# W_proj products part by part over four tiles, and the first expert group ahead of the last feed-forward steps

## The chip, the cores and the metric

The kernel runs on one core of a Trainium2 chip. The core has a matrix engine (PE, TensorE), a vector engine (DVE), a scalar engine (ACT), a general engine (POOL, GpSimd) and a queue that issues transfers (SP). Each engine works through its own instruction list in order, and semaphores order them against one another. The metric is device time in microseconds (us) of one execution.

## The reference, cut to what matters

The input is x, 8 sequences of 1024 rows of 128 numbers: 8192 rows, or 64 tiles of 128 rows. A layer with gated attention comes first. After it, on each row (h is the output of the attention):

```python
x = x + h
m = rms_norm(x)
y = jnp.square(jax.nn.relu(m @ W_fc)) @ W_proj      # W_fc 128x512, W_proj 512x128
x1 = x0 + (x + y)                                   # x0: the kernel's input
t = layernorm(x1)
logits = t @ gate_w.T                               # 8 experts, the best two are taken
expert_out = silu(t @ expert_w.T + expert_b)        # all 8 experts
out = x1 + sum_of_two(expert_out * weight) @ combine_w.T
```

## The kernel before

The kernel is several programs, one behind the other. Those before the last do the attention, about 1970 us of the span. The last one, which the change touches, does the feed-forward part and the experts. It works on 16 groups of four tiles (`NG = 16`, `GRP = 4`), so one instruction often covers 128 partitions by 512 numbers.

**Feed-forward part.** The helper `groups(eng, body, lag, n)` calls `body(g, k)` for g = 0 to n + lag - 1 on each engine; k is the parity of g and chooses one of two buffers. The first and last calls are written out, and those between stand in a hardware loop. In step g an engine works on several groups at once, each at another stage:

- SP loads group g (the input and the attention's result, 256 KB each, L1411 and L1413), stores x1 of group g - 4 (L1416) and t of group g - 5 (L1419). The load of group g waits on `xs_sum`, that is, until DVE has added up the buffer of group g - 2 (L1570).
- POOL squares the loaded group (L1451), takes two small powers (L1454 of group g, L1458 of group g - 3), and takes the low half of t of group g - 4 (L1462).
- PE, in this order: the W_proj products of group g - 3 (L1676), those with W_fc of group g - 2 (L1684 to L1686, four parts of three), the transposes of the normed group g - 1 (L1691), the transposes of t of group g - 4 (L1697), and the logits of group g - 5 (L1703).
- ACT: for group g - 2 the relu (L1626) and the square (L1623) of each of the four W_fc parts, then one copy of the transposes of group g - 1 (L1634) and two of those of t (L1639, L1640).
- DVE, in this order: L1527 (low half of the transposed norm, g - 2), L1531 (the norm's product, g - 1), L1536 (t = (x1 - mean) * rt, g - 4, four instructions), L1542 and L1544 (sum of squares, g), L1557 (x1 of group g - 3, which waits for the W_proj products and frees their bank), the moments (L1560 to L1568), L1570 (`xs_sum`), L1573 (logits of g - 5).

The W_proj products of a group are 16 matmuls over four tiles t and four parts j of the hidden width. They stand tile by tile behind one wait for all four squares.

**Routing and experts.** `shift(i)` (L1499, L1500), `expo(i)` (an exponential on ACT, L1614) and `route(i)` (L1506 to L1520, some twenty DVE instructions) turn logits into two weights for each row. Part 0 is groups 0 and 1: `shift(0)` stands in step 16 on DVE and `route(0)` in step 18. Part 1 is all other groups: `shift(1)` comes behind the last step, `route(1)` behind the reductions of expert group 0. A second list of steps then does the experts for each group: SP loads t (L1429) and x1 (L1432), PE multiplies (L1736 to L1739, 32 matmuls of 512 columns a group), ACT applies silu (L1658), POOL multiplies by the weights (L1474, once a tile), DVE adds up the eight experts (L1597, once a tile), and PE transposes (L1716) and combines (L1723); DVE adds x1 (L1588).

Of the kernel before, what the change touches and what calls it, by code (L numbers as in the profile page):

```python
# [21 lines left out]
ALU = mybir.AluOpType  # L22
# [6 lines left out]
P = 128  # L29
# [41 lines left out]
def delta_moe(nc, x, Wq, Wk, Wv, Wb, Wa, A_log, dt_bias, Wg, o_norm_w, Wo, W_fc, W_proj,  # L71
# [14 lines left out]
    with ExitStack() as ctx:  # L86
# [1278 lines left out]
        def within(g):  # L1365
            return inside(g, NG)

        GW = GRP * P
        EW = NE * P
# [4 lines left out]
        with ExitStack() as c3:  # L1374
# [31 lines left out]
            @b3.sync  # L1406
            def _(sp):
                def body(g, k):
                    if within(g):
                        wait(sp, sem("xs_sum"), g - 1)  # L1410
                        sp.dma_start(t4(xg[k]), x_t[bass.ds(g * GW, GW), :].rearrange("(t p) d -> p t d", p=P)  # L1411
                                     ).then_inc(sem(f"m_in{k}"), 16)
                        sp.dma_start(t4(xpg[k]), gsl(xp_d, g)).then_inc(sem(f"m_in{k}"), 16)  # L1413
                    if within(g - 4):
                        sp.wait_ge(sem("m_x1"), g - 3)
                        sp.dma_start(gsl(x1_d, g - 4), t4(x1g[k])).then_inc(sem(f"x1_out{k}"), 16)  # L1416
                    if within(g - 5):
                        sp.wait_ge(sem("m_split"), g - 4)
                        sp.dma_start(gsl(tT_d, g - 5), t4(tTs[1 - k])).then_inc(sem(f"tT_out{1 - k}"), 16)  # L1419
                groups(sp, body, 5, NG)  # L1420

                def body(g, k):
                    if within(g):
                        if isinstance(g, int) and g < 3:
                            for n in ("tT_out", "x1_out"):
                                for p in ((k,) if g < 2 else (0, 1)):
                                    sp.wait_ge(sem(f"{n}{p}"), 16 if g < 2 else 8 * NG)
                        wait(sp, sem("e_hp"), 2 * GRP * (g - 1))
                        sp.dma_start(t4(tT4[k]), gsl(tT_d, g)).then_inc(sem(f"e_tT{k}"), 16)  # L1429
                    wait(sp, sem("e_ot"), g - 1)  # L1430
                    if within(g):
                        sp.dma_start(t4(x14[k]), gsl(x1_d, g)).then_inc(sem(f"e_x1{k}"), 16)  # L1432
                    if within(g - 2):
                        sp.dma_start(out_t[bass.ds((g - 2) * GW, GW), :].rearrange("(t p) d -> p t d", p=P), t4(ot4[k])
                                     ).then_inc(sem(f"o_out{k}"), 16)
                groups(sp, body, 2, NG)
                for n in ("o_out0", "o_out1"):
                    sp.wait_ge(sem(n), 8 * NG)

            @b3.gpsimd  # L1440
            def _(pool):
# [5 lines left out]
                def body(g, k):  # L1447
# [11 lines left out]
                    if within(g - 4):  # L1459
# [3 lines left out]
                                         ).then_inc(sem("m_split"), 1)  # L1463
                groups(pool, body, 5, NG)

                def body(g, k):
                    if isinstance(g, int) and g * GRP in (PARTS[0][0], PARTS[1][0]):
                        pool.wait_ge(sem("e_wt"), 1 if g == 0 else 2)

                    for j in range(GRP):  # L1470
# [6 lines left out]
                                         .broadcast_to([P, NE, P]), ALU.mult).then_inc(sem("e_wtd"), 1)  # L1477
                groups(pool, body, 0, NG)

            @b3.vector  # L1480
            def _(dve):
# [40 lines left out]
                def body(g, k):  # L1522
# [9 lines left out]
                    if within(g - 4):  # L1532
                        dve.wait_ge(sem("m_r3"), g - 3)
                        wait(dve, sem("m_tTp"), g - 4)
                        for j in range(GRP):
                            ins = v.tensor_scalar(tg[:, j * P:j * P + P], x1g[k][:, j * P:j * P + P], mean[k][:, j:j + 1],  # L1536
                                                  rt[k][:, j:j + 1], ALU.subtract, ALU.mult)
                        ins.then_inc(sem("m_t"), 1)
# [69 lines left out]
            def _(act):  # L1608
# [7 lines left out]
                def body(g, k):  # L1616
# [24 lines left out]
                    if isinstance(g, int) and g == NG + 1:  # L1641
                        expo(0)
                groups(act, body, 5, NG)
                expo(1)

# [4 lines left out]

                def body(g, k):
                    if within(g):
# [9 lines left out]
                    elif within(g - 1):  # L1662
                        mix_out(g - 1)
                groups(act, body, 1, NG)

            @b3.tensor
            def _(pe):
                mm = nc.tensor.matmul

                def body(g, k):  # L1670
                    if within(g - 3):
                        pe.wait_ge(sem("m_h2"), NF * (g - 2))
                        wait(pe, sem("m_x1"), g - 3)
                        for t in range(GRP):
                            for j in range(NF):
                                ins = mm(bank[6][:, t * P:t * P + P], h2[:, j * GW + t * P:j * GW + (t + 1) * P], wpj[:, j, :],  # L1676
                                         start=(j == 0), stop=(j == NF - 1))
                        ins.then_inc(sem("m_pj"), 1)
# [20 lines left out]
                    if within(g - 5):  # L1699
# [5 lines left out]
                        ins.then_inc(sem("m_lgp"), 1)  # L1705
                groups(pe, body, 5, NG)
                pe.wait_ge(sem("m_relu"), NF * NG)
                pe.wait_ge(sem("m_mTl"), NG)
                pe.wait_ge(sem("m_x1"), NG)

# [15 lines left out]

                def body(g, k):
                    if within(g):
                        pe.wait_ge(sem(f"e_tT{k}"), 8 * (g - k) + 16)
                        for j in range(GRP):  # L1730
                            t = g * GRP + j
# [12 lines left out]
                    elif within(g - 1):  # L1744
                        mixed(g - 1, 1 - k)
                        combine(g - 1)
                groups(pe, body, 1, NG)

# [28 lines left out]
```

## Time and profile before

| | us |
|---|---|
| median of three runs | 2316.41 (2315.86 to 2317.76) |
| profiled execution, own time | 2318.02 |
| its span, first to last instruction | 2316.0 |
| PE busy | 2143.3 (93%) |
| DVE busy | 1845.5 (80%) |
| ACT busy | 1592.9 (69%) |
| POOL busy | 1543.1 (67%) |

An engine's busy time over the whole span says little about the last program, which has 346 us of it. What bounds a stage is read from its own stretch: which engine has no idle time there, or which wait ends last. The granted clock is that of PE; 1.00 is 2.4 GHz, 0.50 is 1.2 GHz. In a row of the order of time the columns are start, duration, engine, line, operation, output and input, count, and in brackets the idle time before it and what ended that. A matmul of 128x128 in full precision (f32) leaves two records, so 16 of them are x32. Neighbouring rows overlap by an instruction's tail, so what one group costs is read from start to start.

### The profile page before, as it was taken

What the parts mean: (1) busy time and instruction counts of PE and PEld (TensorE: products, weight loads), DVE (VectorE), ACT (ScalarE), POOL (GpSimd) and SP (SyncE); (2) the same over time, 40 slices, a digit from 0 to 9 for tenths busy, and PEclk for the clock granted to TensorE, in tenths of its full rate; (3) what the DMA queues carried; (4) which work ended last, traced back from release to release, by engine and by line L of the source; (5) the groups of instructions that cost most, each with busy time, mean ns of one, the idle gap of its engine ahead of it and who ended that gap; (6) DMA issues with size and microseconds to landing.
All of it is one profiled execution on the core that took longest, in us unless ns stands there. A gap on an engine that the chain in (4) does not pass through costs nothing. (4 is left out here: it accounts for less than half of the span.)

```text
span 2316.0 us, 70000 instructions
## 1 busy us (share of the span) xinstructions
PE 2143.3 (93%) x24470; PEld 1827.5 (79%) x24470; DVE 1845.5 (80%) x3815; ACT 1592.9 (69%) x3210; POOL 1543.1 (67%) x1042
## 2 busy tenths in 40 slices
PE   6289999999999999999999999999999997688698
PEld 6168888888888888888888888888888886576354
DVE  7658888888888888888888888888888885577798
ACT  2467777777777777777777777777777773466375
POOL 5467677777777777766777777776777773344497
PEclk9989999999999999999999999999999999799799
DMA  6010000000000000000000000000000000333132
GB/s 204 29 33 14 26 25 25 25 25 27 30 30 26 25 25 25 25 25 25 25 25 25 25 25 25 25 25 25 25 25 25 25 27 7 87 109 87 53 88 86
DMA packets 117090, 88.93 MB, mean 38 GB/s; under 512 B 6602, under 2 KB 108114, under 8 KB 117043
## 3 DMA queue, kind: packets, MB, share of 16 engines
q1 hardware_dynamic: 108434, 84.12, 11.9%
q10 hardware_dynamic: 8448, 4.20, 0.6%
q8 instruction: 26, 0.43, 0.1%
q14 instruction: 22, 0.17, 0.0%
q0 software_dynamic: 160, 0.02, 0.0%
HBM read 67.07 MB, written 21.23 MB: 38 GB/s over the span
## 5 line engine op out<-in xcount | busy, mean ns | idle before, releaser
L672 PE MATMUL bank<-arena 128*128 128x128 f32 x7168 | 898.1, 273 | 1.8 <-ACT arena L917 1.5
L672 PEld LDWEIGHTS bank<-arena 128*128 128x128 f32 x7168 | 801.9, 178 | 26.1 <-ACT arena L1006 1.7
L905 ACT ACTIVATE arena<-bank 128x512 f32<-128x512 f32 (+1 forms) x768 | 447.1, 600 | 247.8 <-PE bank L672 164.8
L905 ACT ACTIVATE arena<-bank,wun 128x512 f32<-128x512 f32 x512 | 338.2, 689 | 41.5 <-PE bank L683 37.0
L1336 POOL TENSOR_TENSOR arena<-bI,arena 128x1024 f32<-128x1024 f32 x64 | 152.0, 2375 | 225.7 <-DVE arena L1220 225.7
L691 PE MATMUL bank<-arena 128*128 128x64 f16 x5632 | 248.7, 193 | 20.0 <-DVE arena L1207 12.4
L691 PEld LDWEIGHTS bank<-arena 128*128 128x128 f16 x5632 | 217.1, 98 | 57.1 <-DVE arena L1207 47.8
L700 PE MATMUL bank<-ident,arena 128*128 128x128 f32 x1536 | 226.2, 277 | 13.2 <-DVE arena L1182 6.3
L700 PEld LDWEIGHTS bank<-ident,arena 128*128 128x128 f32 x1536 | 178.6, 143 | 39.6 <-DVE arena L1182 6.5
L1323 POOL TENSOR_TENSOR rsc<-rsc,mhalf 128x8 f32<-128x8 f32 x64 | 104.7, 1636 | 152.2 <-DVE rsc L1177 152.2
L1280 POOL TENSOR_TENSOR arena<-arena,maskbd 128x512 f16<-128x512 f16 x128 | 147.9, 1156 | 86.0 <-ACT arena L990 86.0
L1151 DVE SCALAR_TENSOR_TENSOR arena<-arena,cur,bank 128x128 f32<-128x128 f32 x512 | 143.6, 343 | 50.2 <-PE bank L672 45.0
L913 ACT CAST arena<-bank 128x512 f16<-128x512 f32 x256 | 149.7, 586 | 42.2 <-PE bank L691 38.6
L1142 DVE SCALAR_TENSOR_TENSOR arena<-arena,cur,bank 128x128 f32<-128x128 f32 x512 | 143.7, 343 | 29.4 <-PE bank L672 29.4
L995 ACT CAST Tp<-bank 128x64 f16<-128x64 f32 x384 | 82.7, 215 | 116.9 <-PE bank L736 106.3
L917 ACT CAST arena<-bank 32x256 f16<-32x256 f32 (+1 forms) x320 | 130.1, 407 | 32.6 <-PE bank L691 27.0
L1220 DVE TENSOR_TENSOR_SCAN arena<-alb,bI 128x1024 f32<-128x1024 f32 x64 | 146.2, 2285 | 6.1 <-POOL bI L1299 3.6
L1209 DVE TENSOR_TENSOR arena<-bank,mask 128x512 f16<-128x512 f32 x128 | 88.5, 692 | 75.5 <-PE bank L691 75.5
L1102 DVE SCALAR_TENSOR_TENSOR arena<-bank,cur,arena 128x128 f32<-128x128 f32 x512 | 143.4, 343 | 2.9 <-PE bank L672 0.3
L1474 POOL TENSOR_TENSOR arena<-arena 128x1024 f32<-128x1024 f32 x64 | 120.1, 1905 | 35.9 <-ACT arena L1658 19.7
L1306 POOL TENSOR_TENSOR rk<-ksum,mhalf 128x8 f32<-128x8 f32 x64 | 104.7, 1636 | 53.2 <-DVE ksum L1119 53.2
L1318 POOL TENSOR_TENSOR arena<-arena 128x1024 f32<-128x1024 f32 x64 | 121.2, 1893 | 26.5 <-DVE arena L1142 26.5
(284 smaller groups left out, 5175.5 us busy)
## 6 DMA issues: line engine op xcount, KB each, us to landing
alb<-scratch_al SPq DMA_DIRECT2D x64, 512.0 KB, 3.8
arena<-in_L_attn_x SPq DMA_DIRECT2D x8, 512.0 KB, 3.8
scratch_hT<-arena ACTq DMA_DIRECT2D x16, 256.0 KB, 7.2
hT<-scratch_hT SPq DMA_DIRECT2D x64, 64.0 KB, 3.5
xt<-in_L_attn_x SPq DMA_DIRECT2D x64, 64.0 KB, 1.7
scratch_xp<-xpt SPq DMA_DIRECT2D x64, 64.0 KB, 1.6
arena<-in_L_attn_x SPq DMA_DIRECT2D x16, 256.0 KB, 2.9
arena<-scratch_xp SPq DMA_DIRECT2D x16, 256.0 KB, 3.4
```

The lines of the kernel that those rows point to most:

```text
L672: ins = mm(ps(name, f)[:, j * P:j * P + P], lhs(h), rhs(h), start=(j == 0), stop=(j == HH - 1), skip_group_check=True)
L691: ins = mm(o[:, h * HP:(h + 1) * HP].rearrange("p (g c) -> p g c", c=BLK << lv), col(lhs)(h), halves(col(rhs)(h), lv, part), start=(h == 0 ...
L700: ins = nc.tensor.transpose(ps(name, f)[:, j * P:j * P + P], col(src)(h), ident[:])
L905: a_.activation(hh(dst, f), ps(name, f), func, scale=scale).then_inc(read(name), 1)
L913: ins = a_.copy(halves(dst, lv, part), src.rearrange("p (q c) -> p q c", c=s))
L917: ins = a_.copy(hv(dst)[rows, :, 2 * s * g + s * part:2 * s * g + s * (part + 1)], src.rearrange("p (h c) -> p h c", h=H)[rows, :, g * s:( ...
L1102: ins = v.scalar_tensor_tensor(hv(Rb)[:, h, :], ps("KS", f)[:, j * P:j * P + P], cur[q][:, 2 * H + h:2 * H + h + 1], hv(vbuf[q])[:, h, :], ...
L1142: ins = v.scalar_tensor_tensor(hv(Ob)[:, h, :], hv(Ob)[:, h, :], cur[q][:, H + h:H + h + 1], ps("PD", f)[:, j * P:j * P + P], ALU.mult, AL ...
L1151: ins = v.scalar_tensor_tensor(hv(St)[:, h, :], hv(St)[:, h, :], cur[q][:, 3 * H + h:3 * H + h + 1], ps("SU", f)[:, j * P:j * P + P], ALU. ...
L1220: v.tensor_tensor_scan(Eb, alb[:], bI[:], 0.0, ALU.mult, ALU.add).then_inc(sem("scan"), 1)
L1280: g.tensor_tensor(h4(hh(Nbd, f)), h4(hh(Nhi[p], f)), bcm(maskbd), ALU.mult).then_inc(sem("Nbd"), 1)
L1336: g.tensor_tensor(N32, bI[:], Eb, ALU.subtract).then_inc(sem("Ebn"), 1)
```

## The change

W_proj: the loops over tile and part are exchanged. Part j of all four tiles is multiplied as soon as square j is there, in four batches of four matmuls with one wait each. All 16 now form one accumulation in the bank. The weights that PE loads are the same 16.

The second move is an order. `drain` puts expert group 0 on PE, ACT and POOL ahead of their step 19 of the feed-forward part (`NG + 3`), and `rest` does the other groups behind it. SP issues the loads of t of groups 0 and 1 in step 16, where they stood behind the last store, and waits for all stores before the first load of x1. DVE keeps its order. Beside that, L1536 becomes a `scalar_tensor_tensor`, whose second factor is one number a row, broadcast along it.

```diff
+        def drain(eng, body, lag, last_body):
+            def with_last(g, k):
+                if isinstance(g, int) and g == NG + 3:
+                    last_body(0, 0)
+                body(g, k)
+            groups(eng, with_last, lag, NG)
+
+        def rest(eng, body, lag):
+            for g in range(1, 4):
+                body(g, g % 2)
+            with eng.Fori(4, NG - 3, 2) as g0:
+                body(g0, 0)
+                body(g0 + 1, 1)
+            for g in range(NG - 2, NG + lag):
+                body(g, g % 2)
...
@@ SP
+                    if isinstance(g, int) and g == NG:
+                        for p in range(2):
+                            sp.wait_ge(sem(f"tT_out{p}"), 16)
+                            sp.dma_start(t4(tT4[p]), gsl(tT_d, p)).then_inc(sem(f"e_tT{p}"), 16)
                 groups(sp, body, 5, NG)
+                for n in ("tT_out0", "tT_out1", "x1_out0", "x1_out1"):
+                    sp.wait_ge(sem(n), 8 * NG)
...
@@ POOL
-                groups(pool, body, 5, NG)
-
-                def body(g, k):
+                def expert(g, k):
...
-                groups(pool, body, 0, NG)
+                drain(pool, body, 5, expert)
+                rest(pool, expert, 0)
...
@@ DVE
-                            ins = v.tensor_scalar(tg[:, j * P:j * P + P], x1g[k][:, j * P:j * P + P], mean[k][:, j:j + 1],
-                                                  rt[k][:, j:j + 1], ALU.subtract, ALU.mult)
+                            ins = v.scalar_tensor_tensor(tg[:, j * P:j * P + P], x1g[k][:, j * P:j * P + P], mean[k][:, j:j + 1],
+                                                         rt[k][:, j:j + 1].broadcast_to([P, P]), ALU.subtract, ALU.mult)
...
@@ ACT
-                groups(act, body, 5, NG)
-                expo(1)
...
-                groups(act, body, 1, NG)
+                drain(act, body, 5, expert)
+                expo(1)
+                rest(act, expert, 1)
...
@@ PE
-                        pe.wait_ge(sem("m_h2"), NF * (g - 2))
                         wait(pe, sem("m_x1"), g - 3)
-                        for t in range(GRP):
-                            for j in range(NF):
+                        for j in range(NF):
+                            pe.wait_ge(sem("m_h2"), NF * (g - 3) + j + 1)
+                            for t in range(GRP):
                                 ins = mm(bank[6][:, t * P:t * P + P], h2[:, j * GW + t * P:j * GW + (t + 1) * P], wpj[:, j, :],
-                                         start=(j == 0), stop=(j == NF - 1))
+                                         start=(j == 0 and t == 0), stop=(j == NF - 1 and t == GRP - 1), skip_group_check=True)
...
-                groups(pe, body, 5, NG)
-                pe.wait_ge(sem("m_relu"), NF * NG)
-                pe.wait_ge(sem("m_mTl"), NG)
-                pe.wait_ge(sem("m_x1"), NG)
...
+                        if isinstance(g, int) and g == 0:
+                            pe.wait_ge(sem("m_relu"), NF * NG)
+                            pe.wait_ge(sem("m_mTl"), NG)
...
-                groups(pe, body, 1, NG)
+                drain(pe, body, 5, expert)
+                pe.wait_ge(sem("m_x1"), NG)
+                rest(pe, expert, 1)
```

In the lists below a semaphore can carry the name that its number had in an earlier program: `zp` is `m_h2` (the squares), `w_in` is `m_x1`. First the last W_proj products on PE, before:

```order
L1703 MATMUL bank<-gwT,arena 128x8 [waits crow_ready,mom]
L1703 MATMUL bank<-gwT,arena 128x8 x3
L1676 MATMUL bank<-wpj,arena 128x128 [waits w_in,zp]
L1676 MATMUL bank<-wpj,arena 128x128 x15
L1697 MATMUL bank<-ident,arena 128x128 [waits mom,w_high]
```

The same place in the changed kernel, where L1697 is now the W_proj product and L1718 the transpose of t:

```order
L1724 MATMUL bank<-gwT,arena 128x8 x3
L1697 MATMUL bank<-wpj,arena 128x128 [waits zp,w_in]
L1697 MATMUL bank<-wpj,arena 128x128 x3
L1697 MATMUL bank<-wpj,arena 128x128 [waits zp]
L1697 MATMUL bank<-wpj,arena 128x128 x3
L1697 MATMUL bank<-wpj,arena 128x128 [waits zp]
L1697 MATMUL bank<-wpj,arena 128x128 x3
L1697 MATMUL bank<-wpj,arena 128x128 [waits zp]
L1697 MATMUL bank<-wpj,arena 128x128 x3
L1718 MATMUL bank<-ident,arena 128x128 [waits mom,w_high]
```

One wait in front of sixteen matmuls has become four, each in front of four. Next, PE from its last W_proj products to the first expert products (L1736), before:

```order
L1676 MATMUL bank<-wpj,arena 128x128 x16
L1697 MATMUL bank<-ident,arena 128x128 x4
L1703 MATMUL bank<-gwT,arena 128x8 x4
L1697 MATMUL bank<-ident,arena 128x128 x4
L1703 MATMUL bank<-gwT,arena 128x8 x8
L1736 MATMUL bank<-ewh,arena 128x512
```

and in the changed kernel, where the first four expert rows (L1757 to L1760) stand for the eight alike of group 0:

```order
L1697 MATMUL bank<-wpj,arena 128x128 x16
L1718 MATMUL bank<-ident,arena 128x128 x4
L1724 MATMUL bank<-gwT,arena 128x8 x4
L1757 MATMUL bank<-ewh,arena 128x512
L1758 MATMUL bank<-ewl,arena 128x512
L1759 MATMUL bank<-ewh,arena 128x512
L1760 MATMUL bank<-bpart,pick 128x512
...
L1718 MATMUL bank<-ident,arena 128x128 x4
L1724 MATMUL bank<-gwT,arena 128x8 x8
```

The 32 expert matmuls of group 0 stand ahead of the transposes of t of group 15 and of the logits of groups 14 and 15. Last, POOL, where L1483 takes the low half of t and L1494 multiplies by the weights, in the changed kernel:

```order
L1479 TENSOR_TENSOR arena<-arena,mhalf 128x4
L1483 TENSOR_TENSOR arena<-arena 128x4x128
L1494 TENSOR_TENSOR arena<-arena 128x1024 x4
L1483 TENSOR_TENSOR arena<-arena 128x4x128
L1494 TENSOR_TENSOR arena<-arena 128x1024 x12
```

Before, the last two of L1483's predecessor stood next to one another, and all products by the weights behind them; now four of these come in between.

## Rows read from the trace of the kernel before

**Rows 1.** Stretch; busy PE, PEld, DVE, ACT, POOL (count); granted clock, DMA share, GB/s

```profile
1978.00:2137.00 159.00, 136.66 (x927) 110.90 (x928) 113.54 (x333) 96.05 (x174) 68.66 (x59) 0.92 0.33 94
...
2192.00:2300.00 108.00, 108.00 (x563) 59.57 (x562) 103.67 (x65) 75.94 (x115) 93.17 (x50) 0.98 0.31 90
```

**Rows 2.** PE in order of time: one step, and two other W_proj groups

```profile
1997.12 5.47 PE L1676 MATMUL bank<-wpj,arena 128*128 128x128 f32 x32 [2.27 <-ACT arena L1623]
...
2058.70 5.46 PE L1676 MATMUL bank<-wpj,arena 128*128 128x128 f32 x32 [1.12 <-ACT arena L1623]
...
2096.96 3.84 PE L1676 MATMUL bank<-wpj,arena 128*128 128x128 f32 x32 [1.05 <-ACT arena L1623]
...
2100.64 0.38 PE L1684 MATMUL bank<-arena,wfh 128*128 128x512 f16 x1
...
2103.23 0.60 PE L1691 MATMUL bank<-ident,arena 128*128 128x128 f32 x4
...
2104.10 0.96 PE L1703 MATMUL bank<-gwT,arena 128*128 128x8 f32 x8
...
2106.11 3.84 PE L1676 MATMUL bank<-wpj,arena 128*128 128x128 f32 x32 [1.05 <-ACT arena L1623]
```

**Rows 3.** ACT in order of time: start of a step's relus, and the copy behind the squares

```profile
2101.49 1.33 ACT L1626 ACTIVATE arena<-bank,wun 128x512 f32<-128x512 f32 x2 [3.12 <-PE bank L1686]
...
2105.94 0.59 ACT L1634 CAST arena<-bank 128x512 f16<-128x512 f32 x1
```

**Rows 4.** The load loop: SP, POOL and DVE in order of time

```profile
1995.11 0.38 SPq L1411 DMA_DIRECT2D arena<-in_L_attn_x  x1
...
2087.32 0.41 SPq L1411 DMA_DIRECT2D arena<-in_L_attn_x  x1
...
2091.15 1.04 POOL L1451 TENSOR_TENSOR arena<-arena 128x512 f32<-128x512 f32 x1 [0.47 <-DMA arena<-scratch_xp]
...
2096.35 0.39 SPq L1411 DMA_DIRECT2D arena<-in_L_attn_x  x1
...
2106.55 0.38 SPq L1411 DMA_DIRECT2D arena<-in_L_attn_x  x1
...
2112.86 0.69 DVE L1557 TENSOR_TENSOR arena<-arena,bank 128x512 f32<-128x512 f32 x1
```

**Rows 5.** All 16 transfers of L1413: time from issue to landing

```profile
DMA to landing us min/median/max: 3.0/3.4/4.6
```

**Rows 6.** The transition, in order of time

```profile
2137.40 0.69 DVE L1557 TENSOR_TENSOR arena<-arena,bank 128x512 f32<-128x512 f32 x1 [4.10 <-PE bank L1676]
...
2145.32 1.11 DVE L1536 TENSOR_SCALAR arena<-arena 128x128 f32<-128x128 f32 x4
...
2147.39 1.71 PE L1703 MATMUL bank<-gwT,arena 128*128 128x8 f32 x8
...
2152.24 0.62 DVE L1500 TENSOR_TENSOR arena<-arena 128x448 f32<-128x448 f32 x1
...
2153.49 1.28 ACT L1658 ACT_TABLE_LOAD   x1
...
2157.86 1.90 POOL L1474 TENSOR_TENSOR arena<-arena 128x1024 f32<-128x1024 f32 x1 [7.93 <-ACT arena L1658]
...
2159.79 1.94 DVE L1597 TENSOR_REDUCE arena<-arena 128x128 f32<-128x1024 f32 x1 [6.93 <-POOL arena L1474]
...
2162.46 5.66 DVE L1597 TENSOR_REDUCE arena<-arena 128x128 f32<-128x1024 f32 x3 [0.73 <-POOL arena L1474]
```

**Rows 7.** DVE beside POOL: the same or like instructions, short and held

```profile
L376 DVE SCALAR_TENSOR_TENSOR arena<-arena x6: 692/692/2371, 79.3 to 85.3; 128x512 f32<-128x512 f32 x6
...
80.25 2.33 POOL L297 TENSOR_TENSOR arena<-arena,bpart 33x1024 f32<-33x1024 f32 x1
...
2173.03 1.55 DVE L1514 TENSOR_TENSOR arena<-arena 128x448 f32<-128x448 f32 x1
...
2177.89 0.62 DVE L1514 TENSOR_TENSOR arena<-arena 128x448 f32<-128x448 f32 x1
```

More of the change, by code:

```diff
@@ L1419, in body @@
                         sp.dma_start(gsl(tT_d, g - 5), t4(tTs[1 - k])).then_inc(sem(f"tT_out{1 - k}"), 16)
+                    if isinstance(g, int) and g == NG:
+                        for p in range(2):
+                            sp.wait_ge(sem(f"tT_out{p}"), 16)
+                            sp.dma_start(t4(tT4[p]), gsl(tT_d, p)).then_inc(sem(f"e_tT{p}"), 16)
                 groups(sp, body, 5, NG)
+                for n in ("tT_out0", "tT_out1", "x1_out0", "x1_out1"):
+                    sp.wait_ge(sem(n), 8 * NG)
                 def body(g, k):
                     if within(g):
[L1424 to L1429, printed above, removed]
+                        if not isinstance(g, int) or g > 1:
+                            wait(sp, sem("e_hp"), 2 * GRP * (g - 1))
+                            sp.dma_start(t4(tT4[k]), gsl(tT_d, g)).then_inc(sem(f"e_tT{k}"), 16)
                     wait(sp, sem("e_ot"), g - 1)
@@ L1649, in mix_out, with expert @@
                     a_.copy(mixT, bank[5][:, :]).then_inc(sem("e_mT"), 1)
-                def body(g, k):
+                def expert(g, k):
                     if within(g):
@@ L1725, in combine, with expert @@
                     ins.then_inc(sem("e_op"), 1)
-                def body(g, k):
+                def expert(g, k):
                     if within(g):
                         pe.wait_ge(sem(f"e_tT{k}"), 8 * (g - k) + 16)
+                        if isinstance(g, int) and g == 0:
+                            pe.wait_ge(sem("m_relu"), NF * NG)
+                            pe.wait_ge(sem("m_mTl"), NG)
                         for j in range(GRP):
```

## The prediction

> **What bounds the kernel now.** I first read the busy times of the stretches of the last program [rows 1]. In the feed-forward stretch PE is busy 136.7 of 159 us and DVE 113.5, with a clock of 0.92: nobody is full, so waits set the time. In the expert stretch PE is busy all of 108 us and DVE 103.7. Next the order of time of one step on PE [rows 2]. The reader is to see two things. The W_proj group starts every 9.15 us (2096.96, 2106.11), and ahead of it PE stands idle for 1.05 us, waiting for ACT's squares. And some of these groups take 5.46 us in place of 3.84: there are five (2 start and end the list), where the clock falls to half for part of the group, after an idle time. Chained, a step is: W_proj 3.68 (2096.96 to 2100.64), the first W_fc part 0.81 until the relu at 2101.49, ACT's eight instructions 4.45 until 2105.94, where the last of them overlaps into the wait [rows 2, 3]. That is the loop that W_proj closes: all sixteen products wait for the last square, and the next relu waits for all sixteen.
>
> Then I looked for the next loop beneath it, on SP, POOL and DVE [rows 4]. The load of a group is issued at 2087.32; its second half lands and POOL squares at 2091.15; DVE goes on through the sums, x1, the moments and `xs_sum`; the next load is issued at 2096.35. This is 9.03 us, with no wait in it but for the transfer. Once it was 10.20 (2096.35 to 2106.55). The transfer takes 3.0 to 4.6 us from issue to landing, 3.4 in the median [rows 5]. So the loop that the change cuts has a neighbour that is hardly shorter.
>
> Last the transition [rows 6]. x1 of group 15 starts at X = 2137.40. The first expert reduction starts 22.4 us later, at 2159.79, after 6.93 us of idle time on DVE, and the fourth ends at 2168.12, X + 30.7. From there DVE works nearly without pause to the end, so what the transition saves reaches the end of the span.
>
> **Term 1: steps with loads.** PE's own work in a step at full clock is 2096.96 to 2104.10 and 0.96 for the logits: 8.10 us. With W_proj in four batches the first three are done while ACT still squares; behind the last square come only four matmuls (a quarter of 3.68, 0.92). ACT's loop becomes 4.45 + 0.92 + 0.81 + small gaps, 6.3 us, below PE's 8.10. The weights loaded and the matmuls are as many as before; three more waits a group on semaphores that are mostly up already I cost at nothing (the idle ahead of W_proj covers them; a tenth of a us each would be 4 us over all). Neither loop gets to run, since loads come every 9.03 at best: I take 9.2, the loop seen with 0.2 for the median landing. Load 4 is issued at 1995.11 and load 14 at 2096.35: 101.2 us for ten intervals. They become 92. The last one stays at 10.2. Gain 9.2.
>
> **Term 2: steps behind the last load.** Before, from load 15 at 2106.55 to X: 30.85. After: x1 of group 12 starts 6.3 after the load (2112.86), takes 0.7 and lets W_proj of group 13 go; two PE steps follow, 8.1 and 7.7 (the second without L1691), and W_proj of group 15, 3.9. Together 26.7. Gain 4.1.
>
> **Term 3: the clock.** A group at part half clock costs 1.62 us more (5.46 against 3.84). Before, each of the five added all of it, 8.1 us, which is inside the 101.2. After, such a step has 8.10 + 1.62 = 9.72 of PE work, 0.5 above the load's 9.2. PE still idles about 1 us a step, now until x1 frees its bank, so I leave half the chance that they all stay: a loss of 1.3. Terms 1 to 3: 12.0.
>
> **Term 4: the transition.** DVE's part up to t of group 15 is not touched: `route(0)` ends at 2145.32, X + 7.9, and L1536 takes 1.11. PE can start expert group 0 at X + 1.2 (its transposes and logits come first), as its t was loaded long ago; 32 matmuls at 0.216 (2100.64 to 2103.23 is twelve) are 6.9, to X + 8.1, so they fill time in which PE did nothing and stay out of the way of the transposes. They also keep the clock up. Before, the logits took 1.71 where they take 0.96 at full clock, twice, and the transposes about 0.5 more: of the 5.8 us from the end of L1536 to L1500 (2152.24) 3.8 remain. ACT loads two more tables, 1.28 each [rows 6], the one while it waits for expert products, the other while it waits for `shift(1)`; if that cover went they would cost 2.6. SP's two early loads (about 0.5 each to issue) stand behind all loads that anyone waits for. POOL's four products (1.90 each) start at X + 8.0, when `route(0)` is done, and the low half of t of group 15 comes 7.6 us later; behind it wait only its store and the loads of x1, not needed before the residual of group 0, some 20 us on.
>
> So POOL is busy from X + 8.0 to X + 15.6, exactly beside L1536 and L1500. The rows show what that does: a two-input DVE instruction that takes 0.69 took 2.37 while a POOL product of 2.33 ran, and L1514 took 1.55 beside POOL and 0.62 without [rows 7]. The new form of L1536 is of the kind that was held (L376, both tensors in SBUF). I take two holds of 1.9 less what overlaps, 3.6 us: L1500 then ends at X + 9.0 + 3.8 + 3.6 + 0.6 = X + 17.0, less 0.6 as `shift(1)`'s reduction can run meanwhile. First reduction at X + 16.4, 6.0 earlier; the gap of 0.73 ahead of the second [rows 6] is gone too, since all four products are ready: 6.7. In `route(1)` POOL is now idle for the larger part; L1514 alone lost 0.93 there (1.55 against 0.62) [rows 7], and I take 1.3 for it and the others. Term 4: 8.0. Bounds: no hold at all 6.7 + 3.6 + 1.3 = 11.6; four holds of 1.9 and no gain in `route(1)`, 2.7.
>
> The Trainium skill, page "SBUF — State Buffer", section "Who interferes with whom", says that a DVE instruction with two SBUF inputs contends with a GpSimd instruction that reads SBUF, and that the later one blocks until the first ends. It speaks against the exchange of L1536, which by this rule brings nothing. By the rule the sum is 12.0 + 8.0; if the new form ran free of POOL it would be 12.0 + 9.9. Rows 7 agree with the rule.
>
> **Sum.** 20.0 us. The profiled execution's 2318.02 becomes 2298.0. It lies 1.6 above the median of the runs; against the median I predict 2296.4.
>
> **The rivals.**
> - *PE becomes the bound of the loaded steps* (the load loop shrinks). Then ten steps fall to 8.10, and 11 us more are gained: 2285. For it: PE's 8.10 is the next bound. Against it: the transfer has never landed under 3.0, which makes the loop 8.8 [rows 5]. Chance 0.07.
> - *The feed-forward part gives little*: the loads collide with stores as in the loop of 10.20, or the clock falls in every step (9.72). Ten intervals of 9.9 give 2, the tail 1: with term 4 it is 11, 2305. For it: 4.6 as the longest landing, and PE goes on idling. Chance 0.2.
> - *The transition gives back*: POOL's products hold t of group 15 and `shift(1)` four times, or ACT's table loads lose their cover. Term 4 is 0 to 3: 2303. Chance 0.09.
> - *Slower: the clock stays at half.* Waits now cut W_proj into pieces. If PE ran a whole step at 1.2 GHz it would be 16.2 us against 9.7 before, 15 steps 97 us more. It decides where the mean step passes 9.7 + 8.0/15 = 10.2, that is 2.1 us of lost clock a step, more than one part-slow group in each. For a case at 11 us a step: 2316 + 15 x 1.3 - 8 = 2328. Against it: PE has less idle time than before, not more, and from 2062 on no group was slow. Chance 0.04. The Trainium skill, page "TensorE: Matmul & The Clock Gate", section "A second HAM failure mode: psum-queue depth-cycling", tells of a kernel that idles briefly between groups of matmuls and whose clock therefore swings; the five rows of 5.46 show a mild form.
> - *The exchange does nothing*, as some other wait stands where the squares did, and only term 4 comes: 2308. x1 freeing the bank is such a wait; I count it in the load loop. Chance 0.02.
>
> **How the numbers follow.** The forecast case has the other 0.58, and by the bounds of its terms (landing 3.0 or 3.7, zero to ten slow groups, two or so holds) it spans 2290 to 2302. To leave out no more than 2 in 10 I reach to the cases above it: 2288 to 2306. Faster or slower than by 0.2% (4.6 us) is what a measurement of this kernel can tell. All cases but one lie 8 us or more below 2316.4: faster 0.93, same 0.03, slower 0.04.
>
> **What would show it.** In the trace after: W_proj in batches, three of them ahead of the last square; PE's wait ahead of the first batch ended by DVE's x1 and no longer by ACT; loads issued 9.0 to 9.4 apart; 26 to 27 us from the last load to X; expert matmuls between X + 1 and X + 9 at full clock; DVE's L1536 of group 15 or L1500 stretched beyond 3 us in sum; the first reduction near X + 16 and an expert stage of unchanged length. The prediction is wrong if loads come under 8.8 or above 9.8 apart, or if the transposes of group 15 have to wait for the expert matmuls.

## The result, and the profile after

The changed kernel takes 2302.57 us in the median of four runs (2300.39 to 2303.37), the kernel before 2316.24: a ratio of 0.9938, 95% interval 0.9921 to 0.9955. A second set of five runs of each on another occasion gave 2301.64 (2298.21 to 2303.78) against 2316.19, 0.9936 (0.9922 to 0.9949). So it is faster by 14 to 15 us, where 20 were predicted. The profiled execution took 2300.39, span 2298.7; it is the shortest of the four, and the profiled one before, 2318.02, is longer than all four timed ones. So the two traces lie 17.6 us apart, where the medians lie 13.7 apart.

I read the same three places as before, in the order of the prediction. First the loads on SP (L1429 is now the first load of a group), in order of time: loads 4, 14 and 15.

```profile
1996.17 0.38 SPq L1429 DMA_DIRECT2D arena<-in_L_attn_x  x1
...
2089.66 0.39 SPq L1429 DMA_DIRECT2D arena<-in_L_attn_x  x1
...
2099.09 0.38 SPq L1429 DMA_DIRECT2D arena<-in_L_attn_x  x1
```

Ten intervals take 93.49 us, where they took 101.24 [rows 4], and the eleventh 9.43 where it took 10.20. The interval is 9.35 on average. What the engines wait for says why it is not less (the waits of the changed kernel from 1979 to 2125; total us, times, longest):

```profile
POOL arena L1472 <- DMA arena<-scratch_xp: 29.7, 14, 3.0
DVE arena L1563 <- POOL arena L1472: 28.5, 14, 3.0
...
PE bank L1697 <- DVE arena L1578: 12.7, 10, 1.5
```

POOL waits for the load 14 times, DVE for POOL's squares (L1472) 14 times, and PE's W_proj products (L1697) for DVE's x1 (L1578) ten times. That is the load loop of the prediction from end to end. Now PE and ACT beside it, in order of time:

```profile
2065.94 0.96 PE L1724 MATMUL bank<-gwT,arena 128*128 128x8 f32 x8
2068.13 5.46 PE L1697 MATMUL bank<-wpj,arena 128*128 128x128 f32 x32 [1.23 <-DVE arena L1578]
...
2077.70 3.82 PE L1697 MATMUL bank<-wpj,arena 128*128 128x128 f32 x32
...
2087.17 3.84 PE L1697 MATMUL bank<-wpj,arena 128*128 128x128 f32 x32 [1.39 <-DVE arena L1578]
```

```profile
2085.62 1.15 ACT L1644 ACTIVATE arena<-arena 128x512 f32<-128x512 f32 x2
...
2121.61 1.15 ACT L1644 ACTIVATE arena<-arena 128x512 f32<-128x512 f32 x2
```

The W_proj group at 2087.17 starts 0.4 us after the last square has ended (2085.62 + 1.15), since x1 comes later than the squares. So it is in nine of the thirteen groups that stand in a step with a load (3 to 9, 11 and 12): no batch runs ahead of the last square. The batches overlap with the squares behind the last load, where W_proj of group 15 starts at 2121.18, ahead of its last two squares at 2121.61, behind the slow stretch (2077.70), and at the start of the part:

```profile
1987.48 3.74 PE L1697 MATMUL bank<-wpj,arena 128*128 128x128 f32 x32
1994.08 3.98 PE L1697 MATMUL bank<-wpj,arena 128*128 128x128 f32 x32
2002.58 3.84 PE L1697 MATMUL bank<-wpj,arena 128*128 128x128 f32 x32 [1.06 <-DVE arena L1578]
```

These are groups 0 to 2, 6.60 and 8.50 us apart, where the old order takes 9.14 at full clock. What the batches change in the steps between is seen at 2068.13. There the clock is at half for part of the group, 5.46 us. The next group starts 9.57 us later, with no idle time ahead of it. Before, such a group was followed by the next after 10.8 us and with 1.0 to 1.8 us of idle time. The slow stretch now eats idle time; it used to lengthen the step.

From load 15 to X (x1 of group 15) it takes 25.95 us, where it took 30.85. Then the transition, in order of time:

```profile
2125.04 0.69 DVE L1578 TENSOR_TENSOR arena<-arena,bank 128x512 f32<-128x512 f32 x1 [2.28 <-PE bank L1697]
...
2132.97 6.05 DVE L1557 SCALAR_TENSOR_TENSOR arena<-arena 128x128 f32<-128x128 f32 x4
...
2145.37 7.41 DVE L1618 TENSOR_REDUCE arena<-arena 128x128 f32<-128x1024 f32 x4
2152.69 0.61 DVE L1527 TENSOR_REDUCE arena<-arena 128x56 f32<-128x448 f32 x1
...
2164.81 0.62 DVE L1541 TENSOR_TENSOR arena<-arena 128x448 f32<-128x448 f32 x1
```

```profile
2133.12 7.64 POOL L1494 TENSOR_TENSOR arena<-arena 128x1024 f32<-128x1024 f32 x4 [3.25 <-ACT arena L1677]
```

```profile
2132.81 0.38 PE L1760 MATMUL bank<-bpart,pick 97*128 97x512 bf16 x1
2139.07 1.11 PE L1718 MATMUL bank<-ident,arena 128*128 128x128 f32 x4 [5.87 <-DVE arena L1557]
2139.97 1.71 PE L1724 MATMUL bank<-gwT,arena 128*128 128x8 f32 x8
```

The expert matmuls end at X + 8.1 and the first routing call at X + 8.0, both within 0.1 us of the forecast. But t of group 15 (L1557) takes 6.05 us where it took 1.11. Its four instructions and POOL's four products one by one show how; these are the third and fourth of the one, and the second and third of the other:

```profile
2135.02 1.94 POOL L1494 TENSOR_TENSOR arena<-arena 128x1024 f32<-128x1024 f32 x1
2135.13 1.98 DVE L1557 SCALAR_TENSOR_TENSOR arena<-arena 128x128 f32<-128x128 f32 x1
2136.93 1.94 POOL L1494 TENSOR_TENSOR arena<-arena 128x1024 f32<-128x1024 f32 x1
2137.03 1.98 DVE L1557 SCALAR_TENSOR_TENSOR arena<-arena 128x128 f32<-128x128 f32 x1
```

Each of the last three DVE instructions starts 0.1 us behind the start of a product and ends 0.15 us behind its end. I call that held. Three products have gone by when t is done at 2139.02. PE waits for it 5.87 us, and the transposes and the logits run at 1.11 and 1.71 us, half clock. The clock by stretch (last three columns: granted clock, transfers' share, GB/s):

```profile
2133.00:2139.00 6.00, 0.19 (x1) 0.00 (x0) 6.00 (x5) 0.74 (x2) 5.88 (x4) 0.82 0.00 0
2139.00:2147.00 8.00, 7.56 (x28) 5.42 (x29) 3.19 (x6) 3.86 (x5) 2.92 (x2) 0.50 0.22 64
```

So the first reduction starts at X + 20.3, 2.1 us earlier than before (X + 22.4 [rows 6]) and 3.9 later than predicted. The four end at X + 27.7 (before X + 30.7), and the long routing call at X + 40.4; before it ended at X + 45.1, as in proj_alone and stt_alone below, 44.7 and 45.3.

### The profile page after: what moved, and what is told of

It is laid out like the page before. It is cut to its first block and busy times, and to the rows that moved or that the text cites. A ratio compares the mean times of both kernels' runs of the same rounds, so it can differ in the third digit from the quotient of the medians.

```text
span 2298.7 us, 69946 instructions
## 1 busy us (share of the span) xinstructions
PE 2139.1 (93%) x24470; PEld 1822.7 (79%) x24470; DVE 1841.7 (80%) x3815; ACT 1595.3 (69%) x3212; POOL 1543.8 (67%) x1042
## 5 line engine op out<-in xcount | busy, mean ns | idle before, releaser
L672 PEld LDWEIGHTS bank<-arena 128*128 128x128 f32 x7168 | 803.4, 178 | 26.3 <-ACT arena L1006 1.7
L1494 POOL TENSOR_TENSOR arena<-arena 128x1024 f32<-128x1024 f32 x64 | 119.9, 1901 | 36.6 <-ACT arena L1677 28.2
```

The source lines that it names most:

```text
L672: ins = mm(ps(name, f)[:, j * P:j * P + P], lhs(h), rhs(h), start=(j == 0), stop=(j == HH - 1), skip_group_check=True)
L1494: g_.tensor_tensor(wtd[j].rearrange("p (e d) -> p e d", e=NE), act_o[j].rearrange("p (e d) -> p e d", e=NE), c8(wt)[:, bass.ds(t, 1), :].r ...
```

## The experiments

Every kernel was timed in five rounds beside the kernel before (the row "changed" is the first set, of four runs; the others have 4 to 11 runs). The table gives the medians and ratios, and from each one's trace the ten intervals between loads 4 and 14, the time from the last load to X, and where the first reduction starts and the long routing call ends, counted from X.

| kernel | median us | before us | ratio, 95% interval | ten intervals | last load to X | first reduction | routing call ends |
|---|---|---|---|---|---|---|---|
| before | 2316.24 | | | 101.2 | 30.9 | 22.4 | 45.1 |
| changed | 2302.57 | 2316.24 | 0.9938 [0.9921, 0.9955] | 93.5 | 26.0 | 20.3 | 40.4 |
| after_again | 2301.64 | 2316.19 | 0.9936 [0.9922, 0.9949] | 93.9 | 26.3 | 20.3 | 41.0 |
| proj_alone | 2306.24 | 2317.01 | 0.9952 [0.9939, 0.9966] | 93.9 | 26.0 | 22.6 | 44.7 |
| order_alone | 2311.00 | 2317.01 | 0.9973 [0.9963, 0.9984] | 98.7 | 29.9 | 20.1 | 40.4 |
| after_ts | 2299.95 | 2317.01 | 0.9929 [0.9915, 0.9943] | 93.4 | 26.1 | 20.2 | 40.5 |
| stt_alone | 2316.82 | 2317.01 | 0.9996 [0.9987, 1.0005] | 98.7 | 30.3 | 22.7 | 45.3 |
| pool_behind | 2296.21 | 2316.68 | 0.9915 [0.9902, 0.9929] | 93.6 | 26.3 | 14.4 | 36.2 |
| t15_early | 2296.81 | 2316.68 | 0.9916 [0.9903, 0.9930] | 93.8 | 25.9 | 14.5 | 36.5 |
| xs_early | 2288.68 | 2316.68 | 0.9878 [0.9863, 0.9893] | 84.0 | 26.6 | 20.3 | 41.0 |
| xs_t15 | 2284.54 | 2316.68 | 0.9860 [0.9844, 0.9875] | 82.2 | 26.6 | 14.5 | 36.5 |
| xs_alone | 2316.03 | 2316.86 | 1.0000 [0.9991, 1.0009] | 97.7 | 33.9 | 22.5 | 45.4 |
| xs_pool_behind | 2282.54 | 2316.86 | 0.9855 [0.9840, 0.9870] | 82.6 | 26.6 | 14.4 | 36.2 |

**The parts of the change alone.** My account gave the feed-forward gain to the batches and the rest to the order, and nothing to the new form of L1536. The rival gave the new form a share.

proj_alone, the batches and nothing else:

```diff
-                        pe.wait_ge(sem("m_h2"), NF * (g - 2))
                         wait(pe, sem("m_x1"), g - 3)
-                        for t in range(GRP):
-                            for j in range(NF):
+                        for j in range(NF):
+                            pe.wait_ge(sem("m_h2"), NF * (g - 3) + j + 1)
+                            for t in range(GRP):
...
```

> The kernel before with W_proj part by part and nothing else. My account: the feed-forward stretch gives all of its gain alone, about 13 us (loads 9.2 to 9.5 us apart in place of 10.1, and 26 us from the last load to x1 of group 15 in place of 30.9), and the transition stays at 22.4 us from there to the first expert reduction: 2303 us. Rival (the new form of the product that makes t is what frees DVE and POOL, and the batches need it): loads stay near 10 us apart, 2310 us or more.

Measured: 2306.24, 10.8 us faster than before, not 13. Ten intervals of 93.9 and 26.0 to X are those of the changed kernel, and the transition is that of before. The rival's 10 us apart did not come. The trace has three part-slow groups, at 2011.81, 2032.04 and 2060.02. Here are the first two, with the group behind the first:

```profile
2011.81 5.46 PE L1676 MATMUL bank<-wpj,arena 128*128 128x128 f32 x32 [1.31 <-DVE arena L1557]
2022.78 3.83 PE L1676 MATMUL bank<-wpj,arena 128*128 128x128 f32 x32 [1.25 <-DVE arena L1557]
2032.04 5.46 PE L1676 MATMUL bank<-wpj,arena 128*128 128x128 f32 x32 [1.17 <-DVE arena L1557]
```

Behind the second of them the next load came 9.3 us after the last one; behind the first it took 10.97 (from 2014.37 to 2025.34). So the cover is not whole each time: the first slow group cost the step 1.6 us, as in the kernel before.

order_alone, the opposite half: `drain`, `rest` and SP's early loads as in the changed kernel, with both other edits taken back.

```diff
+                        pe.wait_ge(sem("m_h2"), NF * (g - 2))
                         wait(pe, sem("m_x1"), g - 3)
-                        for j in range(NF):
-                            pe.wait_ge(sem("m_h2"), NF * (g - 3) + j + 1)
-                            for t in range(GRP):
+                        for t in range(GRP):
+                            for j in range(NF):
...
-                            ins = v.scalar_tensor_tensor(
+                            ins = v.tensor_scalar(
```

> The kernel before with expert group 0 and its loads moved ahead, W_proj and the product that makes t as before. My account: feed-forward stretch unchanged, transition shorter by about 4.6 us in all (3.0 at the fourth reduction, 1.7 in the long routing call): 2311.5 us. First reduction about 20 us behind x1 of group 15. Rival (the old two-operand form is held less by POOL's products): first reduction at 16 to 17 us, 2308 us.

Measured: 2311.00, 6.0 us faster. The long routing call ends 4.7 us nearer to X than before, as expected; the rest of the 6.0 the traces don't place. The old form of L1536 is held as long as the new:

```profile
2144.07 5.88 DVE L1557 TENSOR_SCALAR arena<-arena 128x128 f32<-128x128 f32 x4
```

after_ts, the changed kernel with the old form:

```diff
-                            ins = v.scalar_tensor_tensor(tg[...], x1g[...], mean[k][:, j:j + 1],
-                                                         rt[k][:, j:j + 1].broadcast_to([P, P]), ALU.subtract, ALU.mult)
+                            ins = v.tensor_scalar(tg[...], x1g[...], mean[k][:, j:j + 1],
+                                                  rt[k][:, j:j + 1], ALU.subtract, ALU.mult)
```

> The changed kernel with the old tensor_scalar form of the product that makes t. My account: both forms are held by a POOL product that runs beside them, so nothing changes: 2301 to 2303 us, t of group 15 takes 5 to 6 us as in the changed kernel. Rival (the new form is what gets through, or what is held): the time of t of group 15 falls to 1.1 or 3 us and the kernel gains 2 to 5 us, or the steps grow by 0.3 us each and it loses 5.

Measured: 2299.95, its interval over the changed kernel's, and again 5.88 us for t of group 15. It is 1 us below the least that I expected. The two sets of the changed kernel (2302.57 and 2301.64) differ by 0.9 themselves, so this shows no gain.

stt_alone, the kernel before with the new form:

> The kernel before with the new form of the product that makes t and nothing else. My account: it lies in time in which DVE waits anyway and is held by POOL as before: 2316 us, no difference. Rival (it frees POOL's small powers and the low half of t): the load loop gets shorter by 0.3 us, 2312 us.

Measured: no difference, 0.9996. With POOL idle beside it the four instructions take what the old ones took:

```profile
2144.60 1.13 DVE L1536 SCALAR_TENSOR_TENSOR arena<-arena 128x128 f32<-128x128 f32 x4
```

So the change is batches (10.8) and order (6.0); by sum 16.8. after_ts, which has both and was timed with them, gives 17.1; the two sets of the changed kernel give 13.7 and 14.6.

after_again is the changed kernel once more.

> The changed kernel once more, for a second trace and a second set of times, since its first runs spread over 3 us. My account (the profiled execution shows the whole effect: 8.5 us in the steps with loads, 4.9 behind them, 3.0 and 1.7 in the transition): 2299 to 2303 us, loads 9.3 to 9.5 us apart on average whether one or four W_proj groups are part slow, first expert reduction 20.3 us behind x1 of group 15. Rival (the first trace caught a lucky execution): loads 9.7 us apart or more, 2303 us or more.

Measured: 2301.64, with every length of the table within 0.6 us of the first one's. The attention ahead of the last program varies too: the last program's first load was issued at 1969.41 in the trace of before that the prediction rests on, and at 1969.6 to 1971.9 in the twelve others. So differences of one or two us between single traces say nothing.

**What holds the transition.** Two kernels take t of group 15 out of the company of POOL's products, each in another way. pool_behind moves the products:

```diff
-                drain(pool, body, 5, expert)
+                groups(pool, body, 5, NG)
+                expert(0, 0)
                 rest(pool, expert, 0)
```

> The changed kernel, but POOL's four products of expert group 0 stand behind its step 19 again; PE and ACT keep the new order. My account (these products hold t of group 15 for 4.9 us, and PE idles so long that its clock falls): t of group 15 takes 1.1 us, the logits run at full clock, the low half of t comes 12 to 13 us behind X (x1 of group 15), the products go from there, first reduction near X + 15, fourth ends near X + 22.5 in place of 27.7: 2297 us. Rival (the products are what DVE waits for, so putting them later costs): first reduction at X + 20 or later, 2302 us or more.

Measured: 2296.21. t of group 15 is back at 1.13 us, and the first reduction starts at X + 14.4 though POOL starts its products 4.0 us later, counted from X (X + 12.1, and X + 8.1 in the changed kernel). In order of time:

```profile
2132.22 1.13 DVE L1558 SCALAR_TENSOR_TENSOR arena<-arena 128x128 f32<-128x128 f32 x4
2138.66 7.50 DVE L1619 TENSOR_REDUCE arena<-arena 128x128 f32<-128x1024 f32 x4
...
2148.43 1.97 DVE L1533 COPY arena<-arena 128x448 f32<-128x448 f32 x1
...
2151.09 1.55 DVE L1536 TENSOR_TENSOR arena<-arena 128x448 f32<-128x448 f32 x1
```

```profile
2136.36 15.79 POOL L1494 TENSOR_TENSOR arena<-arena 128x1024 f32<-128x1024 f32 x8
```

```profile
2133.90 0.96 PE L1725 MATMUL bank<-gwT,arena 128*128 128x8 f32 x8
2135.23 1.87 PE L1725 MATMUL bank<-gwT,arena 128*128 128x8 f32 x8 [0.37 <-ACT arena L1662]
```

The fourth reduction ends at X + 21.9, 5.9 us earlier than in the changed kernel, but the routing call only 4.2 earlier. Part of the gain is given back, since POOL's products now run beside the routing call until 2152.15 and hold its instructions (1.97 and 1.55 us for rows that take 0.4 and 0.62 alone). Of the logits one group ran at full clock and the second at half; there my account was half right.

t15_early moves DVE's instructions instead (`tprod` is a new helper that holds the four instructions of t):

```diff
-                    if within(g - 4):
+                    if within(g - 4) and not (isinstance(g, int) and g == NG + 3):
...
                     if isinstance(g, int) and g == NG + 2:
+                        tprod(NG + 3, (NG + 3) % 2)
                         route(0)
```

> The changed kernel with DVE's t of group 15 ahead of the first routing call instead of behind it. My account: t runs before POOL's products start and is not held; PE can go on to the transposes behind its expert matmuls with no idle time, so the clock stays up; the routing call ends near X + 10, first reduction near X + 13, fourth ends near X + 20.5: 2295 us. Rival (a chain other than this one sets the reductions, such as POOL's products from the end of the routing call and the table loads): gain under 3 us, 2299 us or more.

Measured: 2296.81, first reduction at X + 14.5, the fourth's end at X + 21.9. I expected X + 13 and X + 20.5. The miss is two more holds: the low half of t of group 14 (1.16 us on POOL) now meets this product (2.02 us in place of 1.13), and `shift(1)`'s subtraction and the long routing call meet POOL's products. Both edits show the hold as the cause: take away the overlap from either side and the first reduction comes 6 us earlier. In pool_behind 4.9 of them are the hold. The other 1.1 lie between the end of t and `shift(1)`'s subtraction, 4.7 us in place of 5.8, since the transposes and the first logits run at full clock.

**What sets the steps with loads.** xs_early brings `xs_sum` forward, past the moments:

```diff
+                    if within(g - 1) and not within(g - 3):
+                        v.tensor_tensor(xsg[1 - k], xg[1 - k], xpg[1 - k], ALU.add).then_inc(sem("xs_sum"), 1)
...
                         dve.wait_ge(sem("m_x1"), c + 1)
+                        if within(g - 1):
+                            v.tensor_tensor(xsg[1 - k], xg[1 - k], xpg[1 - k], ALU.add).then_inc(sem("xs_sum"), 1)
                         for j in range(GRP):
...
-                    if within(g - 1):
-                        v.tensor_tensor(xsg[1 - k], xg[1 - k], xpg[1 - k], ALU.add).then_inc(sem("xs_sum"), 1)
```

> The changed kernel with DVE's sum that frees the load buffers put right behind x1, ahead of the moments, 1.8 us earlier in each step. My account (the loop of load, squares, x1 and this sum sets the steps): loads come 8.1 to 8.4 us apart in place of 9.4, where PE's own 8.1 stops them; 11 intervals gain 11 to 13 us: 2290 us. Rival (PE waits on x1 for a reason other than the load, or the clock takes the rest): loads stay above 9 us apart, 2299 us or more.

Measured: 2288.68, 13 us off the changed kernel. The loads are 8.40 us apart over ten and 8.23 at the end, and PE is busy 102.5 of 105 us (busy times from 1995 to 2100; PE is the second number):

```profile
1995.00:2100.00 105.00, 102.51 (x746) 83.16 (x746) 97.33 (x275) 75.13 (x138) 54.02 (x49) 0.98 0.42 123
```

Its waits in the same stretch:

```profile
POOL arena L1472 <- DMA arena<-scratch_xp: 4.2, 3, 2.0
DVE arena L1563 <- POOL arena L1472: 3.5, 2, 2.1
PE bank L1699 <- DVE arena L1580: 2.2, 2, 1.5
```

The chain of waits for the load has all but gone, and PE's own work bounds the step. The same edit on the kernel before is xs_alone:

> The kernel before with DVE's sum that frees the load buffers right behind x1, and W_proj as before. My account (two loops lie over one another; the one through W_proj takes 9.15 us at full clock and all of each slow stretch): loads come 9.5 to 9.8 us apart, 2312 to 2315 us, so the edit that is worth 13 us behind the batches is worth 1 to 4 here. Rival (the load loop alone sets the steps): loads 8.5 us apart or less, 2302 us.

Measured: 2316.03, a ratio of 1.0000. Under W_proj behind one wait the edit is worth nothing, in the batches 13 us. The order of time on PE shows the old loop at work, waits and all:

```profile
2056.24 3.83 PE L1678 MATMUL bank<-wpj,arena 128*128 128x128 f32 x32 [1.12 <-ACT arena L1625]
2065.38 3.84 PE L1678 MATMUL bank<-wpj,arena 128*128 128x128 f32 x32 [1.04 <-ACT arena L1625]
2074.60 5.46 PE L1678 MATMUL bank<-wpj,arena 128*128 128x128 f32 x32 [1.12 <-ACT arena L1625]
2085.36 3.84 PE L1678 MATMUL bank<-wpj,arena 128*128 128x128 f32 x32 [1.04 <-ACT arena L1625]
```

A step at full clock is 9.14 to 9.22 and the slow one 10.76, and each ends in the wait for ACT's squares. My account held in kind, but its size did not: not even the 1 us that I gave it at the least showed.

**Together.** xs_t15 has the sum and t of group 15 moved, xs_pool_behind the sum and POOL's products.

> Both last edits together: the sum right behind x1, and t of group 15 ahead of the first routing call. If the two accounts hold and the edits are independent, their gains add: 11 to 13 us and about 7 us, 2283 us. Rival (the shorter steps make transfers collide, so the loads give back what they gained): 2290 us or more.

> The changed kernel with the sum right behind x1 and POOL's products of expert group 0 behind its step 19. If the gains add: 13 and about 5 us off the changed kernel's 2300 to 2302, 2283 to 2285 us, the same as with t of group 15 moved. Rival (they interfere): 2288 us or more.

Measured: 2284.54 and 2282.54. Against xs_early that is 4.1 and 6.1 us. Off the changed kernel the same two gave 5 to 6 us; here I had expected about 7 and about 5. The loads keep their 8.2 to 8.3 us, so the edits hardly disturb one another. xs_pool_behind is the fastest kernel of the study, 1.45% below the kernel before and 19 to 20 us below the changed one.

## Why the prediction came out as it did

The time, 2302.57, lies in the range and the direction is right. The gain is 14 us where 20 were forecast, and it went like this, term by term.

- **Term 1, steps with loads: mechanism right, its size overstated.** The load loop did take over, at 9.35 us where I took 9.2. Shown by xs_early: shorten that loop and the steps follow, down to PE's own work. Against the trace of before the gain is 7.7 for the ten intervals and 0.8 for the last, 8.5 (I had 9.2). But that trace was a long one in this stretch: it has five part-slow W_proj groups, the three others with the old order have three. stt_alone and order_alone, whose feed-forward steps have the old W_proj order, took 98.7 us for the ten intervals where it took 101.2. Against them the batches give 5 us. This is 2.5 us of the 6 that are missing; I had read one execution and took its five slow groups for the rule. I had also overlooked where the gain lies. The 9.35 is no shorter than the old step at full clock, 9.14. From W_proj of group 2 to that of group 13, eleven steps, the changed kernel takes 103.2 us (2002.58 to 2105.74) and stt_alone 105.7 (2008.81 to 2114.53): a gain of 2.6, though stt_alone has three slow groups of 1.62 more there, 4.9 in all. The larger part of what the batches give lies at the two ends, where they overlap with the squares. From the first load to the first W_proj group it is 2.1 us (16.5, and 18.6 in stt_alone), from there to group 2 it is 3.2 (15.1, and 18.3), and over the last two steps 2.9 (15.4, and 18.3). With the 2.6 that is the whole gain ahead of X in these two traces, 10.8; the terms here divide the same stretch otherwise.
- **Term 2, behind the last load: right.** Forecast 26.7 us to X, measured 25.9 to 26.6 in all kernels with batches. The gain is 4 to 5 us (I had 4.1).
- **Term 3, the clock: right in kind.** I wrote that a part-slow group would cost 0.5 us in place of 1.62. At 2068.13 the next group came after 9.57, 0.2 above the mean interval. One case in proj_alone still cost 1.6.
- **A detail of term 1 was wrong.** I expected three batches ahead of the last square in each step. In most of the loaded steps the group waits for x1 and starts when all squares are done. What the rows show the batches gain there is that PE catches up after a slow stretch.
- **Term 4, the transition: the step that was mis-sized.** Forecast 8.0, measured 4.7 (the end of the routing call from X + 45.1 to X + 40.4). The expert matmuls, the end of the first routing call, the two table loads and SP's loads fell where I put them. The term that failed is the hold: "I take two holds of 1.9 less what overlaps, 3.6 us". L1557 alone was held for 4.9 (6.05 less 1.13). The hold then put PE to rest for 5.87 us, and the clock, which I had taken as kept up by the expert matmuls, fell to half behind it: the logits took 1.71 and 1.85 us, as in the kernel before. These two are 1.3 and 2 us. A third is the 0.6 us that I took off for `shift(1)`'s reduction: it runs only behind the last logits (2144.17), so nothing of it was hidden. Together they are the 3.9 us by which the first reduction came late. pool_behind and t15_early show the hold. Of the clock they show a part: where PE idled 0.95 us or not at all ahead of the transposes, the first logits ran at full clock and the second at half all the same. Why the second did is not shown. The long routing call, for which I took 1.3 us of relief, gave 1.7.
- **The weighing of the new form of L1536: right.** The Trainium skill, page "SBUF — State Buffer", section "Who interferes with whom", says that a DVE instruction with two SBUF inputs contends with GpSimd's reads. The rows agree: 1.13 us alone, 6.05 beside POOL's products, and 5.88 for the old form. By that page `tensor_scalar` can contend too, in a two-port mode; nothing here tells the modes apart, only that it is held as long.

The sum by experiments is then 5 + 0.8 + 4.3 + 4.7 = 14.8 us, and 14 to 15 are measured.

Of the rivals, none came in full. The one in which the transition gives back is what happened in part: three of POOL's products went by during L1557. The slower rival, a clock at half, did not show; the granted clock of the feed-forward stretch rose from 0.92 to 0.96 (1978 to 2125 after):

```profile
1978.00:2125.00 147.00, 130.09 (x930) 104.68 (x931) 108.05 (x333) 95.81 (x173) 70.91 (x60) 0.96 0.36 104
```

Open stays why a W_proj group is part slow in one step and not in the next. All kernels with PE waiting about 1 us a step have one to five such groups. With the old order they are groups 3, 5 and 7 in stt_alone and order_alone, and 1 and 2 besides in the kernel before; with the batches they are other groups in each kernel.

## What to carry to other kernels

Look for the loop beneath the one that a change cuts, and price the change by the distance between them; then cut that one as well. Where there is next to none, as here, what is left to gain is at the two ends of the pipeline and in the steps that ran slow. Here the second cut (DVE's sum past the moments) was worth 0 us on the old kernel and 13 on the new one. When work is moved forward into an idle stretch, list which instructions it will run beside on engines that hold one another, and not only which it will wait for: POOL's early products cost more than they gave until they or t of group 15 was moved. And before a gain is counted from one trace, look at how many of its steps were slow ones.

## What the runs showed of the hardware

Four short DVE instructions in a row (1.13 us in sum) took 6.05 us beside back-to-back POOL products of 1.9 us each: they don't wait once and go on. The second, third and fourth are held again, each until the product beside it has ended. One hold of 1.9 is the wrong price for a row of short instructions. Reductions, which have one input, are not held: four took 7.50 us in pool_behind (L1619), with POOL's products beside all of them, and 7.41 in the changed kernel (L1618), where POOL began only 3.3 us behind their start.

A table load on ACT took 1.28 us and the next instruction started 0.01 us behind it (2126.57, and 2127.86):

```profile
2126.57 1.28 ACT L1677 ACT_TABLE_LOAD   x1
2127.86 2.58 ACT L1677 ACTIVATE arena<-bank,wun 128x512 f32<-128x512 f32 x4
```
